# Decoder layer on one core: batch 1's chain spread over the tiles in finer steps, batch 0's output from three sums added by VectorE, two last tiles summed by TensorE

**Profiler page.** How to read it: one execution, slowest core, us unless ns; L and a number is a source line. 1 busy time by engine, 2 the same in 40 slices (tenths; PEclk the granted TensorE clock), 3 DMA queues, 4 the chain that set the end, 5 groups by cost and what they waited for, 6 DMA issues and landing times.

```text
span 238.0 us, 3836 instructions
## 1 busy us (share of the span) xinstructions
PE 176.4 (74%) x1268; PEld 121.9 (51%) x1268; DVE 136.1 (57%) x492; ACT 140.0 (59%) x266; POOL 89.0 (37%) x90
## 2 busy tenths in 40 slices
PE   7859898848966784977969578699999999950000
PEld 7549675302100210514317468689999999940000
DVE  2648899899899799696706556834342424200000
ACT  2230047988999979799935844834666665630000
POOL 3441370021000001208710273477622736587730
PEclk9999999985879687587599999999999999995555
DMA  4799808900000000001157981121899435233332
GB/s 121 157 257 303 272 2 207 256 9 1 0 3 0 0 0 0 3 1 34 34 142 274 374 253 14 12 46 60 203 389 388 86 66 66 26 33 33 33 66 44
DMA packets 27168, 25.38 MB, mean 107 GB/s; under 512 B 2143, under 2 KB 24797, under 8 KB 27117
## 3 DMA queue, kind: packets, MB, share of 16 engines
q1 hardware_dynamic: 21277, 21.24, 28.8%
q0 software_dynamic: 5296, 3.65, 12.1%
q10 hardware_dynamic: 576, 0.26, 0.4%
HBM read 9.62 MB, written 7.39 MB: 71 GB/s over the span
## 4 chain that ended last, share of the span: by engine, by line
PE 38%; DVE 25%; ACT 12%; POOL 11%; issue 7%; DMA 5%; POOLq 0%; DVEq 0%
PE bank L784 9%; PE bank L794 9%; ACT ring L548 6%; DVE ring L995 6%; PE bank L699 5%; PE bank L805 5%; POOL total L455 5%; POOL sent L443 4%; PE bank L635 4%; ACT ring L544 3%; DVE stats L901 2%; POOL rstd L386 2%; DMA total<-shared 1%; DMA shared<-in_x_dram 1%; DMA shared<-sent 1%
## 5 line engine op out<-in xcount | busy, mean ns | idle before, releaser
L455 POOL DMA_INDIRECT total<-shared x30 | 46.6, 1554 | 46.1 <-ACT shared L602 24.4
L699 PE MATMUL bank<-ring,w_pad 128*32 128x512 f32 x308 | 52.9, 776 | 14.0 <-ACT ring L548 13.9
L548 ACT ACTIVATE ring<-ring 128x1536 f32<-128x1536 f32 x38 | 56.0, 1473 | 4.6 <-DVE ring L995 4.5
L995 DVE TENSOR_SCALAR ring<-FT,txtT 128x512 f32<-128x512 f32 x114 | 50.1, 500 | 0.5 <-PE bank L699 0.4
L386 POOL TENSOR_TENSOR rstd<-var_eps,minus_half 128x4 f32<-128x4 f32 x8 | 9.5, 1189 | 69.6 <-DVE var_eps L906 69.6
L699 PEld LDWEIGHTS bank<-ring,w_pad 128*32 128x32 f32 x308 | 8.6, 126 | 45.1 <-ACT ring L548 33.6
L544 ACT ACTIVATE ring<-FT,txtT 128x512 f32<-128x512 f32 x40 | 28.2, 710 | 0.0
L1152 DVE COPY hT<-bank 128x128 f32<-128x128 f32 x30 | 8.6, 288 | 33.0 <-PE bank L635 33.0
L443 POOL DMA_INDIRECT sent<-hrow,slot x16 | 18.4, 1152 | 14.7 <-DVE slot L1100 10.1
L602 ACT ACTIVATE shared<-bank,shared 128x128 f32<-128x128 f32 x30 | 11.0, 368 | 15.5 <-PE bank L805 15.5
L784 PE MATMUL bank<-hT,wall 128*128 128x128 f32 x128 | 17.2, 277 | 3.1 <-DVE hT L1152 3.1
(11 more groups left out here) (183 smaller groups left out, 251.5 us busy)
## 6 DMA issues: line engine op xcount, KB each, us to landing
ring<-wall SPq DMA_DIRECT2D x14, 640.0 KB, 5.6
wall<-in_L_ffn_w_dram SPq DMA_DIRECT2D x24, 128.0 KB, 4.7
wall<-in_L_ffn_wg_dram SPq DMA_DIRECT2D x8, 256.0 KB, 4.3
sent<-pad_row SPq DMA_DIRECT2D x2, 975.0 KB, 7.4
shared<-sent SPq DMA_DIRECT2D x2, 780.0 KB, 5.7
total<-pad_row SPq DMA_DIRECT2D x2, 320.0 KB, 5.6
shared<-in_x_dram SPq DMA_DIRECT2D x2, 256.0 KB, 3.9
total<-start_rows SPq DMA_DIRECT2D x2, 256.0 KB, 5.9
```

The costliest lines, as they stand in the source:

```text
L455: nc.gpsimd.indirect_dma_start(out=total[b][side], out_offset=bass.IndirectOffsetOnAxis(ap=hs[:, b, i, TOK:TOK + 1].bitcast(U32), axis=0), ...
L548: last = nc.scalar.activation(ring[:, slot, 0:n - BY_ACT, :], ring[:, slot, 0:n - BY_ACT, :], ACT.Tanh)
L699: mm = nc.tensor.matmul(bank[7][q * QW:(q + 1) * QW, :], w_pad[:, QW - 1 - row:2 * QW - 1 - row], ring[:, slot, i, :], start=(row == 0), s ...
L995: ins = nc.vector.tensor_scalar(ring[:, slot, i, :], FT[:, b, :], txtT[:, b * T + t0 + i:b * T + t0 + i + 1], None, ALU.add)
```

**Old kernel.**

| what | before |
|---|---|
| median of three runs | 240.24 us (238.63 to 246.47) |
| the profiled execution: its own time, its span | 239.78 us, 238.0 us |
| busy: TensorE, VectorE, ScalarE, GpSimd | 176.4, 136.1, 140.0, 89.0 us |
| TensorE busy in 125 to 135 us, 135 to 162 us, 162 to 174 us | 7.14 of 10, 22.22 of 27, 12.00 of 12 us |
| GpSimd idle before a combine: until another combine landed | 12.5 us, 5 times |
| GpSimd idle before an add of the even sum: until the copy of the odd one landed | 6.3 us, 2 times |
| VectorE's add of a scalar to 128x512 f32 | 0.500 us |
| landing of a combine, smallest, median, largest | 3.0, 3.4, 8.5 us |

**Computes.**

```python
x = x + linear_attention(layernorm(x))
x = x + cross_attention(layernorm(x), ctx)
h = layernorm(x)
topv, topi = top_k(h @ gate_w + gate_b, 2)
probs = softmax(topv)
out = zeros_like(h)
for e in range(8):
    we = sum(probs * (topi == e), axis=-1)
    x1, x2 = h @ w1[e] + b1[e], h @ w2[e] + b2[e]
    y = silu((x1 * x2) @ wg[e] + bg[e]) @ w3[e] + b3[e]
    out = out + we[..., None] * y
return x + out
```

**Modification.** The tables that place batch 1's chain among the tiles get other numbers, and three of its steps are cut in two. Batch 0 has three sums, batch 1 two. Both batches' sums are loaded into SBUF by the SyncE queue, added by VectorE and stored from there. The last two tiles of batch 1 are not combined by DMA: GpSimd writes the token numbers once, VectorE compares them with the tiles' tokens (a one-hot matrix times the probability), and TensorE multiplies that matrix by the tile into PSUM, from which VectorE adds. SyncE's program is reordered: the weight copies for batch 1 start before its rows are loaded, and the store of batch 1's starting rows follows them.

```diff
+SUMS = (3, 2)
+LAST = 2
-        chain_pe = {4: [6], 5: [7], 6: [9], 8: [10], 9: [11], 10: [12]}
-        chain_z = {0: ["max"], 1: [2], 4: [6], 5: [7], 8: [10], 9: [11], 10: [12]}
-        chain_hT = {2: [4], 3: [5], 5: ["used"], 6: [8, 9, "we", "owner"]}
-        chain_silu, chain_y = {1: [1]}, {2: [3], 5: [7]}
-        RSTD_AT, ROWS_AT, SCATTER_AT = 3, 4, 6
+        SUMMED = [NT if b + 1 < B else NT - LAST for b in range(B)]
+        sum_bank = [end_bank[B - 1], x1_bank[0]]
+        chain_pe = [{0: [0], 5: [6], 6: [9], 8: [10]}, {5: [7], 8: [11]}, {8: [12]}]
+        chain_act = [{1: [1], 6: [7]}, {}, {2: [3]}]
+        chain_dve = [{2: ["sums"], 3: [4], 5: [5], 6: [7, "used"], 8: [10, 11], 9: [12]},
+                     {0: ["max"], 1: [2], 3: ["stats"], 5: [6], 6: [8, 9, "slots"], 7: ["we", "owner"]}]
+        RSTD_AT, ROWS_AT, SCATTER_AT = 1, 3, 5
+        LOAD_AT = 8
+        TOKENS_AT, FIRST_SUM_AT, MATCH_AT = 20, 25, 26
...
+            def load_sums(b):
+                sp.wait_ge(start_stored[b], 16)
+                for i in range(SUMS[b]):
+                    sp.wait_ge(combined[b][i], 16 * len(range(i, SUMMED[b], SUMS[b])))
+                    rows_of = start_rows[:, b] if i == 0 else hrow[:, b, i - 1, :, 0:D]
+                    sp.dma_start(rows_of, total[b][i][0:L].rearrange("(c p) d -> p c d", p=P)).then_inc(sums_in[b], 16)
+            def store_rows(b):
+                sp.wait_ge(v["rows"], b + 1)
+                sp.dma_start(out[b].rearrange("(c p) d -> p c d", p=P), start_rows[:, b]).then_inc(out_stored, 16)
+            load_slots(0)
+            store_start(0)
+            sp.wait_ge(t["rho"], B * GROUPS)
+            sp.wait_ge(weights_in, 16 * 4 * E)
+            for k in range(OVER):
+                copy_weights(0, k)
+            for i in range(E, NT):
+                copy_weights(1, i - E)
+                if i == LOAD_AT:
+                    load_slots(1)
+            store_start(1)
             for b in range(B):
-                sp.wait_ge(combined[b][1], odd)
-                sp.dma_start(out[b], total[b][1][0:L]).then_inc(odd_copied[b], 16)
+                load_sums(b)
+                store_rows(b)
...
-                turn, side = divmod(i, 2)
+                turn, side = divmod(i, SUMS[b])
...
-            def add_even(b):
-                pool.wait_ge(odd_copied[b], 16)
-                pool.wait_ge(combined[b][0], 16 * ((NT + 1) // 2))
-                nc.gpsimd.dma_start(out[b], total[b][0][0:L], accum_op=ALU.add, max_dma_last_dim=2048)\
-                    .then_inc(out_stored, 16)
...
-            for i in range(NT):
+            pool.wait_ge(t["rho"], B * GROUPS)
+            nc.gpsimd.iota(token_i, pattern=[[1, L]], base=0, channel_multiplier=0).then_inc(tokens_ready, 1)
+            for i in range(SUMMED[0]):
...
-            add_even(0)
-            for i in range(NT):
+            for i in range(SUMMED[1]):
                 combine(1, i)
-            add_even(1)
...
+            def tile_sum(n):
+                b, i = divmod(n, NT)
+                j = i - SUMMED[b]
+                pe.wait_ge(v["match"], 1)
+                pe.wait_ge(a["y"], n + 1)
+                for c in range(C):
+                    mm = nc.tensor.matmul(sum_bank[j][:, c * P:(c + 1) * P], match[:, j, c * P:(c + 1) * P], ys[:, i, :],
+                                          start=True, stop=True)
+                mm.then_inc(t["sum"], 1)
...
+                if n == TILES:
+                    tile_sum(n - 2)
                 if positive(n):
                     tile_down(n - 1)
...
+            tile_sum(TILES - 1)
...
+            def match_last():
+                b = B - 1
+                dve.wait_ge(slots_in[b][1], 16)
+                link(nc.vector.tensor_copy(last_token[:], hs[:, b, NT - LAST:NT, TOK].bitcast(I32)))
+                for j in range(LAST):
+                    ins = nc.vector.tensor_scalar(match[:, j, :], token_f, last_token[:, j:j + 1],
+                                                  hs[:, b, NT - LAST + j, PROB:PROB + 1], ALU.is_equal, ALU.mult)
+                ins.then_inc(v["match"], 1)
+            def add_sums(b):
+                dve.wait_ge(sums_in[b], 16 * SUMS[b])
+                for i in range(1, SUMS[b]):
+                    ins = nc.vector.tensor_tensor(start_rows[:, b], start_rows[:, b], hrow[:, b, i - 1, :, 0:D], ALU.add)
+                    if i + 1 < SUMS[b] or b + 1 == B:
+                        link(ins)
+                return ins
...
+                if n == TOKENS_AT:
+                    dve.wait_ge(tokens_ready, 1)
+                    link(nc.vector.tensor_copy(token_f, token_i))
+                if n == FIRST_SUM_AT:
+                    add_sums(0).then_inc(v["rows"], 1)
+                if n == MATCH_AT:
+                    match_last()
+            add_sums(1)
+            for j in range(LAST):
+                dve.wait_ge(t["sum"], j + 1)
+                more = sum_bank[j][:, :].rearrange("p (c d) -> p c d", c=C)
+                ins = nc.vector.tensor_tensor(start_rows[:, 1], start_rows[:, 1], more, ALU.add)
```

More of the change, by code:

```diff
@@ L206, in decoder_layer_program @@
         over_cols = sb("over_cols", [P, B, 3 * FC, OVER])
+        last_token = sb("last_token", [P, LAST])
         hT = sb("hT", [P, 2, P])
@@ L213, in decoder_layer_program @@
         sent = [nc.dram_tensor(f"sent{b}", [NT * P, ROW], F32, kind="Internal").ap() for b in range(B)]
-        total = [[nc.dram_tensor(f"total{b}_{i}", [L + P, D], F32, kind="Internal").ap() for i in range(2)]
+        total = [[nc.dram_tensor(f"total{b}_{i}", [L + P, D], F32, kind="Internal").ap() for i in range(SUMS[b])]
                  for b in range(B)]
+        SUMMED = [NT if b + 1 < B else NT - LAST for b in range(B)]
+        PADS = 16 * (B + sum(SUMS))
+        room = ring[:].rearrange("p r g l -> p (r g l)")[:, OVER * WCOL:]
+        token_i = room[:, 0:L].bitcast(I32)
+        token_f = room[:, L:2 * L]
+        match = room[:, 2 * L:(2 + LAST) * L].rearrange("p (j l) -> p j l", j=LAST)
         x_in = [sem(f"x_in{b}") for b in range(B)]
@@ L225, in decoder_layer_program @@
         slots_in = [[sem(f"slots_in{b}_{i}") for i in range(2)] for b in range(B)]
-        combined = [[sem(f"combined{b}_{i}") for i in range(2)] for b in range(B)]
+        combined = [[sem(f"combined{b}_{i}") for i in range(SUMS[b])] for b in range(B)]
+        sums_in = [sem(f"sums_in{b}") for b in range(B)]
         over_w_in = [[sem(f"over_w_in{b}_{k}") for k in range(OVER)] for b in range(B)]
-        odd_copied = [sem(f"odd_copied{b}") for b in range(B)]
         out_stored = sem("out_stored")
@@ L231, in decoder_layer_program @@
             sem(n) for n in ("zeroed", "ident_ready", "consts_ready", "rstd_ready", "pool_rows"))
-        route_ready, pad_ready, second_rows = (
-            sem(n) for n in ("route_ready", "pad_ready", "second_rows"))
+        route_ready, pad_ready, second_rows, tokens_ready = (
+            sem(n) for n in ("route_ready", "pad_ready", "second_rows", "tokens_ready"))
         chain = sem("vector_chain")
@@ L238, in decoder_layer_program @@
             "centred", "rhoT", "exp_in", "wsbs_pre", "x2", "h2", "h2T", "dtop", "probs", "used", "slot", "owner",
-            "over_cols", "z", "hT", "we", "weT", "start")}
+            "over_cols", "z", "hT", "we", "weT", "start", "match", "rows", "att", "first")}
         copied = {n: sem("copied_" + n) for n in ("h0T", "qET", "h1T", "FT")}
@@ L245, in decoder_layer_program @@
             "cols", "WvWo", "txt", "h0T", "q", "k", "kE", "qET", "AT", "C", "out", "h1T", "FT", "rhoT",
-            "rho", "h2T", "gate", "rank", "hT", "up", "g", "y", "over_cols", "weT", "b3")}
+            "rho", "h2T", "gate", "rank", "hT", "up", "g", "y", "over_cols", "weT", "b3", "sum")}
         block = stack.enter_context(nc.Block())
@@ L272, in decoder_layer_program @@
         end_act = {N0 + 3: [1], N0 + 5: [3], N0 + 10: [7]}
-        end_dve = {(N0 + 7, 0): [0], (N0 + 7, 2): ["max"], (N0 + 9, 2): [2], (N0 + 10, 2): [4], (N0 + 12, 0): [5],
-                   (N0 + 13, 0): [6], (N0 + 14, 0): [7], (N0 + 14, 2): ["used", 8], (N0 + 15, 0): [9, "we", "owner"],
+        end_dve = {(N0 + 7, 0): [0], (N0 + 7, 2): ["max"], (N0 + 9, 2): [2, "sums"], (N0 + 10, 2): [4, "stats"], (N0 + 12, 0): [5],
+                   (N0 + 13, 0): [6], (N0 + 14, 0): [7], (N0 + 14, 2): ["used", 8], (N0 + 15, 0): [9, "slots", "we", "owner"],
                    (N0 + 15, 2): [10], (N0 + 16, 2): [11], (N0 + 18, 1): [12]}
@@ L341, in _, with load_slots @@
                 sp.dma_start(total[b][0][L:L + P], pad_row[:, 0:D]).then_inc(pads_stored, 16)
-                sp.dma_start(total[b][1].rearrange("(c p) d -> p c d", p=P),
-                             zeros.broadcast_to([P, C + 1, D])).then_inc(pads_stored, 16)
-            for b in range(B):
+                for i in range(1, SUMS[b]):
+                    sp.dma_start(total[b][i].rearrange("(c p) d -> p c d", p=P),
```

(63 more changed lines are left out.)

**Outcome.** Run time went down by 5.6%.

The changed kernel took 226.38 us (median of 4 runs, 225.19 to 228.64) against 240.29 us before (4 runs, 238.63 to 246.47): 13.9 us less, ratio 0.9442 with a 95% interval of 0.9367 to 0.9517. Its profiled execution took 225.19 us, with a span of 223.4 us. The runs of the kernel before spread by 7 to 9 us on one chip.

The account below looks back on a forecast made before the run. GpSimd's queue was taken to bound the kernel: last combine at about 209 us plus a 13.3 us tail gives a span of 222.3 us, with 1.8 us between span and time 224 us; predicted 223.5 us, range 217.5 to 230.5 us.

Parts of the forecast that it names:

- The end is set by GpSimd.: End of the kernel: GpSimd's queue ends last, its last combine starting at 227.04 us, after TensorE's last tile at 211.1 us.
- TensorE's own end: End of TensorE's work in the changed kernel: near 207 us, close to the last combine, so more can't be had.
- though no landing holds them: Last eight combines after 211.34 us, kernel before: 1.96 us apart, with no wait for an earlier combine to land.
- Two combines fewer, 3.9 us: End of GpSimd's queue: the change takes two combines out, 3.9 us.
- the longer tail: After the last combine: landing, load, three VectorE additions, store and end take 13.3 us against 11.0 us before.
- The accumulating add between the batches, 4.4 us: GpSimd's queue between batches: adding batch 0's even sum leaves it, 3.11 + 0.96 + 0.3 = 4.4 us.
- The third sum saves about 6 us of waits for landings: GpSimd's queue: a third sum removes about 6 us of the 12.5 us idle for landings.
- 3.5 us of waits remain: GpSimd's queue behind batch 1's scatter: 3.5 us of remaining waits, added to the 205.7 us reached by count alone.
- the list of savings: GpSimd's queue: 3.9 us of combines, 4.4 us of add, 6 us of waits, scatter about 3 us sooner.
- about 209 us: Start of the last combine in the changed kernel, moved there from 227.04 us.
- the count of 22 steps: Last combine by count alone: 165.57 - 3 us, then 22 steps of 1.96 us, is 205.7 us, plus 3.5 us waits.
- The finer steps start the scatter about 3 us sooner.: Batch 1's chain, 125 to 162 us: some 4 of TensorE's 7.6 us idle come back, scatter about 3 us sooner.

**Why the prediction was right, and what it mis-sized.**

The prediction was 223.5 us with a range of 217.5 to 230.5 us; the kernel took 226.38 us (240.29 before). The direction, the range and the main mechanism, GpSimd's queue, held. The gain was 13.9 us where 16.7 were forecast. The waits in that queue were mis-sized and its pace misread, and an earlier start that no term forecast made up for most of the miss.

**The main cause.** GpSimd's queue of combines (indirect DMAs that add one tile each to a sum in DRAM) sets the end, and the change starts the queue earlier and makes it shorter. From batch 1's scatter (the DMAs that send its rows out by expert, in the same queue) to the end of the span the changed kernel needs 74.8 us, the kernel before 82.7 and 81.9 us in two traces: about 7.5 us. From the end of text scoring to that scatter it needs 26.2 us against 29.2 and 34.1 us. Undone one at a time in the changed kernel, the parts cost: the finer steps 4.8 us (231.2 us), the third sum 3.0 us (229.38 us), TensorE's one-hot sums of the last two tiles 2.3 us (228.72 us). The runs of the last two overlap with those of the changed kernel (225.19 to 228.64 us), but their traces agree in size: 3.3 and 2.0 us more behind the scatter. With all three undone, and only VectorE's adds and SyncE's new order left, the kernel took 236.5 us: 10.1 us more, the sum of the three. The rest, 240.2 - 236.5 = 3.7 us by medians and 5.6 us between the traces behind the scatter, goes with the stop of 4.4 us between the batches that VectorE's adds remove; by its times alone this last part is not told from no change.

Point by point:

- *"The end is set by GpSimd."* Right. With both last tiles given back to GpSimd the kernel became 2.3 us slower, and the two added combines followed at the pace of those ahead of them, without waiting for a tile. One reading was wrong: I took the tile that left ScalarE at 211.1 us for the last; it was the last but one, and the last left at 213.4 us. It entered nothing, since TensorE doesn't set the end: TensorE's own end was forecast near 207 us; after the change its last sum is done at 207.4 us, the last combine is issued at 210.7 us.
- *The last combines follow each other every 1.96 us, "though no landing holds them".* The figure is right, its reason was misread. In the kernel before each of these combines starts 0.73 to 0.77 us after the one two places ahead, on the same sum, has landed; a landing takes 3.2 us, and (3.2 + 0.73) / 2 is 1.96 us. Where the awaited landing is long past, a step took 1.83 to 1.90 us in all eight traces, one step excepted. So 1.96 us is what two sums allow, and batch 1 still has two; a third one for it was not tried.
- *Two combines fewer, 3.9 us, less the longer tail.* Right in kind: 1.6 us net were forecast, 2.3 us measured. The tail after the last combine was forecast at 13.3 us and measured 12.7 us (landing 3.34, issue of the load 0.5, load 3.46, three adds 2.1, store and end 3.2).
- *The accumulating add between the batches, 4.4 us.* Right in kind: batch 1's first combine follows at once. Behind the scatter the traces give 5.6 us with SyncE's new order, which was not separated.
- *The third sum saves about 6 us of waits for landings, and 3.5 us of waits remain.* This is the term that was mis-sized. With two sums for batch 0 instead of three the queue needed 3.9 us longer and the kernel 3.0 us; and beyond 1.96 us a step the changed kernel still waits 8.8 us, 5.3 us more than I allowed for. Of these 8.8 us, 5.2 lie in batch 0: while the 640 KB weight copies run, a combine lands in 7.4 us in the median, not 3.3, and three steps of 1.96 us don't cover that. The other 3.6 us lie in batch 1 with its two sums; 2.5 of them are one step, behind a combine that took 6.07 us to land while batch 0's output rows were being stored. The sum was also at odds with itself: the kernel before waits 16.4 us beyond 1.96 us a step, and 16.4 - 4.4 - 6 leaves 6.0 us, not 3.5; and the list of savings that leads to "about 209 us" leaves out the combine that the earlier scatter adds behind itself, which the count of 22 steps has.
- *The finer steps start the scatter about 3 us sooner.* Right for the profiled pair, counted from the end of scoring (29.2 to 26.2 us), and low over all traces. Without a drop of the clock in either, the gain is 4.0 us (29.2 to 25.2 us, the best trace with either set of steps); over four traces each it is 5.7 us (mean 31.9 to 26.2 us). TensorE's idle time between 125 and 162 us, of which I expected some 4 us back, fell from 7.6 to 3.4 us. With the old steps TensorE stood still for 2.8 to 2.9 us while VectorE worked through the softmax sums, and in three of four traces the clock was at its lower level (1.2 GHz) when it resumed; with the finer steps the longest stall there is 1.85 us, and the clock was low behind it in one trace of four. Part of it is given back: the scatter moved ahead of one combine, which adds one step of 2 us to the queue behind it. With the finer steps alone the stretch behind the scatter grew from 82.7 to 84.4 us, and the time fell by 4.5 us (236.63 against 241.1 us), part of it ahead of the end of scoring, where the steps don't act.
- *What I did not forecast.* In the profiled pair, text scoring, which the change leaves alone but for a few stores and semaphores, ended 3.7 us earlier after the change (122.4 against 126.1 us). A second trace of the kernel before ended it at 123.6 us, so 2.5 us come and go with no change at all. Over four traces with the old steps the mean is 125.8 us, over four with the finer steps 123.0 us; the ranges (123.6 to 127.2, 122.3 to 124.1) overlap, and whether this is more than chance stays open.
- *How close the forecast came is in part luck.* The last combine was forecast at about 209 us and came at 210.7 us, but by two misses that offset each other: the waits were 5.3 us longer, and the first combine behind the scatter came 3.7 us sooner than forecast (158.86 instead of 165.57 - 3 = 162.57 us), by as much as scoring ended earlier. Without those 3.7 us the profiled execution would have taken about 229 us, still in the range, but near its upper end.

**What to carry to other kernels.**

When a queue on one engine sets the end, count its steps behind the last thing that holds it, and ask what sets the step before you multiply: here 1.96 us looked like the engine's pace and was the time to land, shared by two buffers. A start that keeps a fixed distance from an earlier landing (0.73 us here) gives such a wait away, even where the profile labels the gap as issue. Price the waits with the landing times of the stretch they fall in, not with those of the quiet tail. Rotating over one more buffer shortens each wait only by the step added; compare that with the landing under load before you count the wait as gone. A step of a dependent chain that is moved earlier can push other work behind it: count what changes places.

**What the runs showed of the hardware.**

- A combine of 128 rows landed in about 3.3 us on quiet DMA engines and in 7 to 8 us (median 7.4 us in the changed kernel, 7.9 us in the one with two sums for batch 0) while 640 KB copies within SBUF ran. Those issued just ahead of the store of 256 KB of output rows took 3.9 to 6.1 us.
- An accumulating indirect DMA of 128 rows kept GpSimd busy for 1.54 us and could follow the one before it after 1.83 to 1.90 us; one that waited for an earlier landing started 0.73 us after that landing.
- The granted clock differed from one execution to the next in the same instruction stream: 0.71 and 0.88 between 50 and 120 us in two traces of the kernel before. After the same stall of 2.8 to 2.9 us TensorE resumed at its lower level (1.2 GHz) in three traces and at its upper level (2.4 GHz) in one; eight products took 2.08 us or 1.16 us.
- An idle time put down to one engine can belong to another: 4.67 and 5.03 us were labelled as waits for ScalarE, whose tile had been done 12 us before the first of the two combines was issued; the combine waited for an earlier landing.
